# Two groups to a 16,928-byte row in two slots, square products one group late, and a folding product at the end

### What is the reference?

```python
# x: (512, 12500) f32; W_lin (1, 12500), factors (12500, 16), W1 (128, 16), W2 (64, 128), W3 (1, 64)
x_reg = x @ W_lin.T + b_lin
emb = x @ factors
sum_squared = jnp.square(emb.sum(axis=1))
squared_sum = (jnp.square(x) @ jnp.square(factors)).sum(axis=1)
h = jax.nn.relu(emb @ W1.T + b1)
h = jax.nn.relu(h @ W2.T + b2)
dnn_out = h @ W3.T + b3
z = x_reg + 0.5 * (sum_squared - squared_sum)[:, None] + dnn_out
y = (0.5 + jax.nn.sigmoid(z) * 5.0).squeeze()
```

### Which lines change?

A slot now holds two groups side by side, a row of 4232 f32 (16,928 bytes) per partition, and there are two such slots; the last pair comes as two transfers of one group each. The first transfer brings all of the second group with it, and a 32 x 32 identity for each band. The buffers of squares and of their weights go from four to two. In step g TensorE multiplies the samples of group g first and then the squares of group g-1, and a slot is asked for again when both of its groups have been multiplied and squared. GpSimd passes on the arrival of a pair to the engines that wait for its second group. At the end, the squares of the last group go by row products straight into `fin`; the ends 0 to 3 are multiplied by quarters into a second block of the `sums` bank (`whole`), into which the copied `emb` bank is folded by the identity; and the first layer takes four matmuls that write all 128 rows where it took 16 of 32 rows. (Names only changed: `pair` to `couple`.)

```diff
-STRIDE = -(-ROW // P) * P
-RING = 4
+PAIR = 2 * ROW
+RING = 2
 LAPS = 6
-
-
-GROUPS = LAPS * RING
+PAIRS = LAPS * RING
+GROUPS = 2 * PAIRS
...
-EARLY = RING - 1
+EARLY = 1
...
+EXTRA = ENDS * W + QUAD
+FIRST = HEAD * B + GW + ROW + EXTRA
+END_W = RING * PAIR
+FOLD = END_W + ENDS * W
...
-        sq = sb("sq", [P, RING, XW])
-        fsq = sb("fsq", [P, RING, GROUP * E])
-
-        gz = sb("gz", [P, RING, GROUP * ROWS])
+        sq = sb("sq", [P, 2, XW])
+        fsq = sb("fsq", [P, 2, GROUP * E])
+
+        gz = sb("gz", [P, 2, GROUP * ROWS])
...
-        def slot_row(r, a, b):
-            at = (r - 1) % RING * STRIDE
+        def pair_row(r, a, b):
+
+            at = (r - 1) % RING * PAIR
             return xw[:, at + a:at + b]
+
+        def slot_row(g, a, b):
+            return pair_row(g // 2, g % 2 * ROW + a, g % 2 * ROW + b)
...
+        whole = sums[:, BLOCK:2 * BLOCK]
+
+        def h1_quarter(q):
+            return h1[:, q * B:q * B + BLOCK]
...
-            sp.dma_start(xw[:, END_W + ENDS * W - FIRST:END_W + ENDS * W], first).then_inc(loaded[0], 16)
-            for n in range(1, GROUPS):
+            sp.dma_start(xw[:, END_W + EXTRA - FIRST:END_W + EXTRA], first).then_inc(loaded[0], 16)
+            for n in range(1, PAIRS):
+                r = n % RING
                 if n >= RING:
-                    sp.wait_ge(embedded, n - RING + 1)
-                    sp.wait_ge(act_squared, n - RING + 2)
-                    sp.wait_ge(dve_squared, n - RING + 2)
-                sp.dma_start(slot_row(n % RING, 0, ROW), groups[n - 1, :, 0:ROW]).then_inc(loaded[n % RING], 16)
+                    used = 2 * (n - RING + 1)
+                    sp.wait_ge(embedded, used)
+                    sp.wait_ge(act_squared, used + 1)
+                    sp.wait_ge(dve_squared, used + 1)
+                if n < PAIRS - 1:
+                    sp.dma_start(pair_row(r, 0, PAIR), pairs[n - 1]).then_inc(loaded[r], 16)
+                else:
+                    sp.dma_start(pair_row(r, 0, ROW), lasts[0]).then_inc(loaded[r], 16)
+                    sp.dma_start(pair_row(r, ROW, PAIR), lasts[1]).then_inc(last_loaded, 16)
...
-            nc.gpsimd.memset(samples(0, 0, XW - HEAD * B), 0.0).then_inc(rest_zeroed, 1)
-            nc.gpsimd.memset(gz[:, EARLY, :], 0.0).then_inc(g_done, 1)
-            nc.gpsimd.memset(gz[:, 0:EARLY, :], 0.0).then_inc(squares_used, EARLY)
-            nc.gpsimd.memset(sq[:, RING - 1, SHARE:XW], 0.0).then_inc(dve_squared, 1)
+            nc.gpsimd.memset(slot_row(0, 0, XW - HEAD * B), 0.0).then_inc(rest_zeroed, 1)
+            nc.gpsimd.memset(gz[:, 1, :], 0.0).then_inc(g_done, 1)
+            nc.gpsimd.memset(gz[:, 0, :], 0.0).then_inc(squares_used, EARLY)
+            nc.gpsimd.memset(sq[:, 1, SHARE:XW], 0.0).then_inc(dve_squared, 1)
+            for n in range(PAIRS - 1):
+                pool.wait_ge(loaded[n % RING], (n // RING + 1) * 16)
+                pool.sem_inc(seconds, 1)
+            pool.wait_ge(last_loaded, 16)
+            pool.sem_inc(seconds, 1)
 
         @block.scalar
         def _(act):
             act.wait_ge(rest_zeroed, 1)
             act.wait_ge(act_squared, 1)
             with act.Fori(0, LAPS) as lap:
-                for r in range(RING):
-                    act.wait_ge(loaded[r], (lap + 1) * 16)
-                    act.wait_ge(squares_used, lap * RING + r + 1)
-                    nc.scalar.activation(sq[:, r, 0:SHARE], samples(r, 0, SHARE), ACT.Square).then_inc(act_squared, 1)
-
-            for t in (1, 2):
-                act.wait_ge(end_loaded[t], 16)
-                nc.scalar.activation(sqe[:, t, :], xe[:, t, :], ACT.Square).then_inc(end_squared, 1)
+                for g in range(2 * RING):
+                    if g % 2 == 0:
+                        act.wait_ge(loaded[g // 2], (lap + 1) * 16)
+                    else:
+                        act.wait_ge(seconds, lap * RING + g // 2 + 1)
+                    act.wait_ge(squares_used, lap * 2 * RING + g + 1)
+                    nc.scalar.activation(sq[:, g % 2, 0:SHARE], slot_row(g, 0, SHARE), ACT.Square).then_inc(act_squared, 1)
+
+            act.wait_ge(squares_used, EARLY + GROUPS)
+            nc.scalar.copy(emb_sb[:, :], emb[:, :]).then_inc(groups_copied, 1)
+            act.wait_ge(end_loaded[1], 16)
+            nc.scalar.activation(sqe[:, 1, :], xe[:, 1, :], ACT.Square).then_inc(end_squared, 1)
             act.wait_ge(embedded, GROUPS + 1)
-            for q in range(TILES):
-                nc.scalar.copy(emb_sb[:, quarter(q)], emb[:, quarter(q)]).then_inc(emb_copied[q], 1)
-            for q in (2, 3):
-                act.wait_ge(h1_done, q + 1)
-                nc.scalar.activation(h1_sb[:, quarter(q)], h1[q][:, 0:BLOCK], ACT.Relu).then_inc(h1_relu[q], 1)
+            nc.scalar.copy(whole_sb[:, :], whole).then_inc(whole_copied, 1)
+            act.wait_ge(end_loaded[3], 16)
+            nc.scalar.activation(sqe[:, 3, :], xe[:, 3, :], ACT.Square).then_inc(end_squared, 1)
+            act.wait_ge(h1_done, 1)
+            for q in (1, 3):
+                nc.scalar.activation(h1_sb[:, quarter(q)], h1_quarter(q), ACT.Relu).then_inc(h1_relu[q], 1)
             act.wait_ge(par_loaded, 16)
             for k in (0, 1):
                 act.wait_ge(h2_done, 2 * k + 2)
-                nc.scalar.activation(h2_sb[:, pair(k)], h2_bank[k][:, 0:BLOCK], ACT.Relu, bias=b2).then_inc(h2_relu, 1)
+                nc.scalar.activation(h2_sb[:, couple(k)], h2_bank[k][:, 0:BLOCK], ACT.Relu, bias=b2).then_inc(h2_relu, 1)
...
             dve.wait_ge(g_done, 1)
             dve.wait_ge(dve_squared, 1)
             with dve.Fori(0, LAPS) as lap:
-                for r in range(RING):
-                    dve.wait_ge(loaded[r], (lap + 1) * 16)
-                    dve.wait_ge(squares_used, lap * RING + r + 1)
-                    slot = fsq[:, r, :].rearrange("p (c k) -> p c k", k=E)
-                    factor_squares(slot, factors(slot_row(r, XW, ROW))).then_inc(fsq_done, 1)
-                    dve.wait_ge(fsq_done, lap * RING + r + 1)
-                    sums_at = gz[:, r, :].rearrange("p (c k) -> p c k", k=ROWS)[:, :, W]
+                for g in range(2 * RING):
+                    if g % 2 == 0:
+                        dve.wait_ge(loaded[g // 2], (lap + 1) * 16)
+                    else:
+                        dve.wait_ge(seconds, lap * RING + g // 2 + 1)
+                    dve.wait_ge(squares_used, lap * 2 * RING + g + 1)
+                    slot = fsq[:, g % 2, :].rearrange("p (c k) -> p c k", k=E)
+                    factor_squares(slot, factors(slot_row(g, XW, ROW))).then_inc(fsq_done, 1)
+                    dve.wait_ge(fsq_done, lap * 2 * RING + g + 1)
+                    sums_at = gz[:, g % 2, :].rearrange("p (c k) -> p c k", k=ROWS)[:, :, W]
                     nc.vector.tensor_reduce(sums_at, slot, AX_X, ALU.add).then_inc(g_done, 1)
-                    x = samples(r, SHARE, XW)
-                    nc.vector.tensor_tensor(sq[:, r, SHARE:XW], x, x, ALU.mult).then_inc(dve_squared, 1)
+                    x = slot_row(g, SHARE, XW)
+                    nc.vector.tensor_tensor(sq[:, g % 2, SHARE:XW], x, x, ALU.mult).then_inc(dve_squared, 1)
 
             def scaled(out, a, t, b, op):
                 return nc.vector.scalar_tensor_tensor(out=out, in0=a, scalar=ge[:, t:t + 1], in1=b, op0=ALU.mult, op1=op)
             dve.wait_ge(end_loaded[0], 16)
             dve.wait_ge(end_g, 1)
             scaled(part[:, 0, :], xe[:, 0, :], 0, xe[:, 0, :], ALU.mult).then_inc(part_done, 1)
+            dve.wait_ge(end_loaded[2], 16)
+            scaled(sqe[:, 2, :], xe[:, 2, :], 2, xe[:, 2, :], ALU.mult).then_inc(third_scaled, 1)
             dve.wait_ge(end_squared, 1)
             dve.wait_ge(part_done, 1)
             scaled(part[:, 1, :], sqe[:, 1, :], 1, part[:, 0, :], ALU.add).then_inc(ends_added, 1)
-            dve.wait_ge(end_loaded[3], 16)
-            scaled(sqe[:, 3, :], xe[:, 3, :], 3, xe[:, 3, :], ALU.mult).then_inc(last_squared, 1)
-            for q in (0, 1):
-                dve.wait_ge(h1_done, q + 1)
-                nc.vector.tensor_scalar(h1_sb[:, quarter(q)], h1[q][:, 0:BLOCK], 0.0, None, ALU.max).then_inc(h1_relu[q], 1)
+            dve.wait_ge(h1_done, 1)
+            for q in (0, 2):
+                nc.vector.tensor_scalar(h1_sb[:, quarter(q)], h1_quarter(q), 0.0, None, ALU.max).then_inc(h1_relu[q], 1)
 
             dve.wait_ge(par_loaded, 16)
             dve.wait_ge(sums_done, 1)
                 return nc.tensor.matmul(acc, weights, data, start=False, stop=True, skip_group_check=True)
 
             pe.wait_ge(inits_set, 3)
-            for acc in (sums, fin):
-                nc.tensor.matmul(acc[:, 0:BLOCK], zeros[:, 0:P], zeros[:, 0:BLOCK], start=True, stop=True)
+            nc.tensor.matmul(sums[:, 0:2 * BLOCK], zeros[:, 0:P], zeros[:, 0:2 * BLOCK], start=True, stop=True)
+            nc.tensor.matmul(fin[:, 0:BLOCK], zeros[:, 0:P], zeros[:, 0:BLOCK], start=True, stop=True)
```

(157 more changed lines are left out.)

### What does the profiler show before the change?

One profiled execution on the slowest core, in us unless ns is written; L12 is line 12 of the kernel. 1 busy time (PEld: TensorE's weight loads), 2 busy tenths in 40 slices (PEclk: granted clock), 3 DMA queues, 4 the chain that ended last, 5 costly groups with the idle time before them and its releaser, 6 DMA issues.

```text
span 72.6 us, 1415 instructions
## 1 busy us (share of the span) xinstructions
PE 57.4 (79%) x523; PEld 11.0 (15%) x523; DVE 37.4 (51%) x87; ACT 35.3 (49%) x37; POOL 2.1 (3%) x8
## 2 busy tenths in 40 slices
PE   0799978779779777977977887797797789799940
PEld 0212101010110100101010010111101001034910
DVE  4655562474375257347436635733753562489520
ACT  5262562464266257336526624633652572486630
POOL 7400000000000000000000000000000000000000
DMA  1999999999999999999999999999999999993000
GB/s 13 345 399 424 424 424 429 410 429 424 415 420 434 410 420 420 424 420 415 420 429 415 415 420 424 424 415 420 424 415 424 429 410 420 387 409 100 0 0 1
DMA packets 4185, 26.69 MB, mean 368 GB/s; under 512 B 468, under 2 KB 600, under 8 KB 1240
## 3 DMA queue, kind: packets, MB, share of 16 engines
q1 hardware_dynamic: 4184, 26.67, 89.5%
HBM read 26.66 MB, written 0.00 MB: 367 GB/s over the span
## 4 chain that ended last, share of the span: by engine, by line
DMA 59%; DVE 17%; PE 17%; issue 2%; ACT 0%; DVEq 0%; SPq 0%
DMA xw<-groups 59%; PE emb L277 14%; DVE sq L248 8%; DVE fsq L221 2%; DVE gz L246 2%; PE fin L277 2%; DVE sq L228 2%; PE h L328 1%; DVE ones L225 1%; DVE line L267 1%; DVE s L270 0%; ACT sig L216 0%; DVE zeros L223 0%; PE sums L277 0%; DVE y L272 0%
## 5 line engine op out<-in xcount | busy, mean ns | idle before, releaser
L200 ACT ACTIVATE sq<-xw 128x1280 f32<-128x1280 f32 x24 | 30.5, 1270 | 32.3 <-PE emb L277 27.5
L277 PE MATMUL emb<-sq,gz 128*18 128x512 f32 x200 | 27.2, 614 | 10.3 <-DVE sq L248 9.7
L277 PE MATMUL emb<-xw 128*17 128x512 f32 x192 | 26.0, 615 | 0.3
L248 DVE TENSOR_TENSOR sq<-xw 128x768 f32<-128x768 f32 x24 | 22.8, 949 | 0.0
L221 DVE SCALAR_TENSOR_TENSOR fsq<-xw 128x64 f32<-128x64 f32 x24 | 5.4, 225 | 28.1 <-PE emb L277 25.9
L277 PEld LDWEIGHTS emb<-sq,gz 128*18 128x18 f32 x200 | 4.2, 96 | 31.9 <-ACT sq L200 30.7
L277 PEld LDWEIGHTS emb<-xw 128*17 128x17 f32 x192 | 3.4, 96 | 22.5 <-DMA xw<-groups 20.8
L246 DVE TENSOR_REDUCE gz<-fsq 128x4 f32<-128x64 f32 x24 | 5.3, 222 | 0.8
L281 PE MATMUL sums<-zeros 32*128 32x128 bf16 x1 | 0.3, 284 | 1.8 <-DVE pick L227 1.8
L193 ACT ACT_TABLE_LOAD x1 | 1.3, 1283 | 0.7 <-PEq L410 0.7
L277 PE MATMUL emb<-xe,xw 128*17 128x128 f32 x32 | 1.4, 274 | 0.0
(11 more groups left out here) (42 smaller groups left out, 13.0 us busy)
## 6 DMA issues: line engine op xcount, KB each, us to landing
xw<-groups SPq DMA_DIRECT2D x23, 1058.0 KB, 8.8
xe<-ends SPq DMA_DIRECT2D x4, 256.0 KB, 9.3
xw<-first SPq DMA_DIRECT2D x1, 580.0 KB, 3.5
par<-params SPq DMA_DIRECT2D x1, 102.0 KB, 9.3
out<-y SPq DMA_DIRECT2D x1, 2.0 KB
```

Of the source, the lines that this page charges most:

```text
L200: nc.scalar.activation(sq[:, r, 0:SHARE], samples(r, 0, SHARE), ACT.Square).then_inc(act_squared, 1)
L248: nc.vector.tensor_tensor(sq[:, r, SHARE:XW], x, x, ALU.mult).then_inc(dve_squared, 1)
L277: return nc.tensor.matmul(acc, weights, data, start=False, stop=True, skip_group_check=True)
```

### What were the times without the change?

| | |
|---|---|
| time, median of 3 runs | 74.47 us |
| the profiled execution | 74.4 us, span 72.6 us, granted TensorE clock 1.0 |
| TensorE busy | 57.4 us (79%) |
| VectorE busy | 37.4 us (51%) |
| ScalarE busy | 35.3 us (49%) |
| DMA | 26.69 MB, mean 368 GB/s over the span |
| chain that ended last | DMA 59%, DVE 17%, PE 17%, issue 2% |

### Faster or slower?

The edit cost 20.8% of the run time.

The changed kernel takes 90.58 us, the median of 4 runs (89.25 to 91.89), against 74.47 us for the kernel before; the ratio is 1.208, with a 95% interval of 1.198 to 1.218. It is 16 us slower, where 3 were forecast.

The account below looks back on a forecast made before the run. The kernel was taken as bound by its input stream: 74.47 + 3.0 (stream gaps) + 1.2 (start) - 0.5 (longer rows) - 0.3 (tail) = 77.9, less a little partial overlap: 77.6 us, range 75.0 to 79.3.

Parts of the forecast that it names:

- the two terms of a double period: Input stream: 3.7 us from landing to next request, then a transfer of 2.05 + 5.12 us on an idle queue.
- 3.7 us to the next request: Slot release: 0.05 + 1.05 + 1.06 us on TensorE, then about 1.45 for three VectorE steps.
- Two pairs in 10.9 us: Steady stream: 3.7 + 2.05 + 5.12 us where 10.3 are needed; 0.6 lost five times, 3 us.
- 7.17 us from issue to landing on an idle queue: A pair's transfer: 2.05 us overhead, read from the first transfer of 0.59 MB, plus 5.12 us.
- not 6.75: Start: the first transfer, now 1.69 MB, lands near 6.75 us.
- Pair 2, the first that has to wait for a slot, comes 1.2 us late: Start: late first landing and slow first TensorE products (1.84 us for 8) delay pair 2 by some 1.2 us.
- Longer rows give 0.5 us back: Input packets: a few ns saved per packet, 0.04 us per pair, 0.5 us in all.
- The tail gains 0.3 us: After the last sample products: fewer copies and matmuls, less the new fold and its copy, gain 0.3 us.
- It ends faster if an issue reaches the DMA engines within 0.8 us: Steady stream, rival: no gap opens, cheaper rows and shorter tail remain, 73.7 us; chance of faster 0.16.
- the 1.4 that had been inferred: Steady stream: time in us for an issue to reach the DMA engines, as the prediction inferred it.
- 0.6 us of forecast gap per double period: Steady stream: two pairs take 10.9 us where 10.3 are needed, 0.6 lost five times.

Follow-up runs that it names:

- the second such kernel: The changed kernel with matmuls of a constant tile in TensorE's waits, 14 before the loop, then 4 and 8 in place of 6 and 11: 89.37 us, ratio 1.205.

### Why was the prediction wrong?

The direction was right and so was the place: with two slots of a pair the input queue runs dry. The forecast was 77.6 us, with 79.3 as its upper end; the kernel takes 90.58 us, against 74.47 before. The loss was undersized by a factor of five: the two terms of a double period (the time in which two pairs come in), the time from a landing to the next request and the time of a transfer on an idle queue, were both too small.

**Main cause.** A pair lands as one, so work on its first group begins only when the second has landed, and the slot is asked for 3.4 to 5.1 us after the landing (5.4 at the start), with one pair left in flight. The queue runs empty, or nearly so, at every second pair, and what comes after each restart is slow. When each pair came as two transfers of one group each, asked for together when the whole slot had been used, but with the first group used while the second arrived, the kernel took 78.55 us; with the engines made to wait for both halves it took 91.71 us. That wait, with what follows from it, is worth 13.2 us. With a third slot, and all else as in the change, it took 74.81 us. The 16,928-byte rows, the late square products and the folding end are in that last kernel too, and there they cost 0.6 us in sum (0.4 to 0.7). The forecast had the wait for the whole pair, within its 3.7 us to the next request; its sizes were off, as told below. How much of the late request is owed to the new order of the products alone, with two slots, was not tried.

**Two pairs in 10.9 us, where the full stream needs 10.3.** This is the step that failed. TensorE starts on every second pair at 21.13, 34.14, 47.42, 61.02 and 73.41, so two pairs take 13.0, 13.3, 13.6 and 12.4 us. Both terms of the 10.9 were too small:

- The slot was to be asked for 3.7 us after a landing, with TensorE's products at the length that they had in the full stream (8 in 1.05 us). It is 3.4 us when TensorE has waited under 1 us, but 4.7 to 5.1 us in the four cases after waits of 3.3 to 3.9 us, as part of the products then run slowly (8 in up to 1.95 us). The granted clock of 21.1 to 27.0 us was 0.76, and of 34.1 to 39.8 us 0.70: between its two levels, 1.2 and 2.4 GHz, so part of the stretch was spent at the lower. The slow first products of the kernel before had been read as a matter of the start alone. The Trainium skill, "TensorE: Matmul & The Clock Gate", Part 1, says that the low clock is the state at rest and activity lifts it; the trace agrees, with 1.91 against 1.05 us for the same eight instructions. When matmuls of a constant tile, whose results nobody used, filled TensorE's waits, the profiled stream became 4.1 us shorter, though the time only 1.2 us, inside the change's own scatter; and runs of such kernels with a mean granted clock of 1.00 took 88.72 to 91.94 us. The clock's own share stays open.
- The transfer was to take 7.17 us from issue to landing on an idle queue. It took 7.7 to 8.8 us (8.2 us when issued at 25.9 and in use at 34.1). The overhead had been taken from a first transfer of 0.59 MB, and the rest scaled at the full rate. The records of the packets show why that is too little. The first began 0.9 us after the issue, and in the three breaks in which no packet at all was under way it took another 0.6 to 1.3 us until sixteen were. The first packet on an engine took up to 2.4 us, against a median of 0.63. The landing waits for the slowest of the 16 engines (for the pair of 21.1 us the first was done at 20.3, the last at 21.1). The first transfer, too, landed at 7.9 and not 6.75.

Together 4.8 + 8.2 = 13.0 us for the double period from 21.1 to 34.1. The four double periods take 52.3 - 4 x 10.3 = 11 us more than in the kernel before, out of the 15.9 by which the last group comes later (TensorE starts on it at 63.70 before and at 79.61 after).

**Pair 2, the first that has to wait for a slot, comes 1.2 us late.** It comes 3.8 us late: TensorE started on the same data at 17.29 in the kernel before, and at 21.13 here. The pair was asked for at 13.3, 5.4 us after the first landing. The same two terms are in it.

**Longer rows give 0.5 us back.** They do, and more: the packets at their median lengths come to 61.0 us per engine before and 59.6 after. In the kernel with three slots, where nothing else is in the way, the stream lasts 60.9 us against 61.5. A part was counted twice: the forecast took 5.12 us for a pair in each of the five double periods, which has 0.04 us of the gain in it, and took off 0.5 us besides.

**The tail gains 0.3 us.** It loses 0.3. From the last group's last packet to the issue of the output it takes 7.4 us before (63.21 to 70.57) and 7.7 after (79.15 to 86.81). The wide first layer takes 0.50 us in place of 1.08, but the copy of all 512 columns, the fold and the second copy stand ahead of it, from 81.6 to 83.2.

**It ends faster if an issue reaches the DMA engines within 0.8 us.** It reached them in 0.9 us, near that bound and well below the 1.4 that had been inferred, and the queue still ran dry, as the request came so late and the packets behind a restart were slow. The Trainium skill, "DMA: Bandwidth & Descriptors", section "Anatomy of one DMA", gives a transfer by way of GpSimd a fixed 2.0 us, most of it at its end. These transfers are issued by SyncE, and here the larger part lies at the beginning: 0.9 us to the first packet, and 0.4 us from the last packet to TensorE at work (26.64 to 27.03, where the queue was empty behind the pair and its last packet can be told). What came on top was within the stream of packets.

### What carries over to other kernels?

With n slots, the n - 1 transfers that are queued have to last from a landing to the next request, and from that request to a full stream. Count both at the worst case, with the consumer's clock low and with the restart of the DMA queue, and not from a trace in which neither ever stopped. A slot of twice the size lands late and is given back late: if rows are to be long and memory allows, add a slot (three pairs took 74.81 us); if not, let the halves land with semaphores of their own (78.55 us), and perhaps give them back singly too (77.55 us, which the scatter of the runs doesn't tell apart from 78.55). None of these was faster than the kernel before, with its four slots of one group. Once a stream broke, each break also slowed what came after it: here 0.6 us of forecast gap per double period became 2.1 to 3.3.

### What did the runs show of the hardware that was not expected?

- A DMA queue that starts again after it ran empty is slow beyond its latency. Of the change's 1280 packets of 16,928 bytes, with a median of 631 ns, 130 took over 1.3 times as long, the longest 2442 ns. Most began within 1.5 us of a restart, the rest mainly at the head of the pair behind it. With three slots the same packets took 644 ns at most. Short rows do the same: the longest of the 8464-byte packets took 1741 ns, against a median of 320, when both halves were waited for; with three slots, where only the last pair has such rows, it was 332 ns. What in the machine slows them was not found out.
- A disturbed stream doesn't fall back into step at once. With the extra matmuls, transfers asked for 2.9 and 3.2 us before the one ahead of them had landed still came 7.2 and 7.3 us behind it, where a pair's packets at their median take 5.05 us.
- With constant matmuls in TensorE's waits, which nobody needs, the products at landings took 1.05 us for 8 up to 36 us of the run. But waits of 2.2 and 2.6 us behind such work were followed by slow products again (1.39 and 1.91 us for 8), while a wait of 2.35 us at 53.0 in the second such kernel and one of 2.50 us at 73.4 in the change were not.
- At the start of the change eight products took 1.91 to 1.94 us while the profile gives a granted clock of 1.00 for 7.9 to 12.9 us. There the record of the clock doesn't show what the durations do, so the slow first products are told by their length alone.
